# Six layer-1 matmuls, four transposes in a row and one 512-column dense product per step

**Profile.** How to read it: one execution, slowest core, us unless ns; L and a number is a source line. 1 busy time by engine, 2 the same in 40 slices (tenths; PEclk the granted TensorE clock), 3 DMA queues, 4 the chain that set the end, 5 groups by cost and what they waited for, 6 DMA issues and landing times.

```text
span 370.4 us, 6825 instructions
## 1 busy us (share of the span) xinstructions
PE 358.5 (97%) x2172; PEld 281.7 (76%) x2172; DVE 227.3 (61%) x868; ACT 271.4 (73%) x539; POOL 214.5 (58%) x243
## 2 busy tenths in 40 slices
PE   6989799999999999999999999999999999999896
PEld 4767577777777777777777777777777777777675
DVE  4335545545555555655557766677766777777774
ACT  5588997888888778776787676776766766666635
POOL 6777777777777736757466667367765566000000
PEclk9999999999999999999999999999999999999999
DMA  5788787766777746666556576366667479200000
GB/s 153 191 243 252 230 296 219 211 190 190 217 200 204 220 119 169 184 185 190 166 162 180 157 216 205 104 188 185 183 161 215 117 164 169 55 2 2 0 2 0
DMA packets 22449, 60.17 MB, mean 162 GB/s; under 512 B 4962, under 2 KB 5346, under 8 KB 22416
## 3 DMA queue, kind: packets, MB, share of 16 engines
q0 software_dynamic: 13312, 44.42, 44.1%
q1 hardware_dynamic: 8960, 15.33, 14.0%
q10 hardware_dynamic: 144, 0.01, 0.0%
HBM read 58.95 MB, written 0.79 MB: 161 GB/s over the span
## 4 chain that ended last, share of the span: by engine, by line
PE 89%; ACT 5%; DVE 3%; issue 2%; DMA 1%; SPq 0%; ACTq 0%
PE acc L738 64%; PE xps L696 11%; PE xps L719 10%; ACT xhi L445 1%; PE xps L806 1%; PE xps L672 1%; ACT kept L383 1%; DVE xlo L582 1%; DMA kept<-small 1%; ACT xps L434 1%; PE acc L752 1%; ACT kept L385 1%; ACT dense L420 1%; PE acc L831 1%; DVE product L566 0%
## 5 line engine op out<-in xcount | busy, mean ns | idle before, releaser
L356 POOL DMA_INDIRECT gath<-table,idx x208 | 206.4, 992 | 68.9 <-issue 58.4
L582 DVE TENSOR_TENSOR xlo<-xps,xhi 128x512 fp32r<-128x512 f32 x167 | 115.3, 691 | 127.8 <-ACT xhi L445 127.3
L434 ACT ACTIVATE xps<-xps 128x512 f32<-128x512 f32 x170 | 99.4, 585 | 77.2 <-PE xps L696 76.6
L738 PE MATMUL acc<-xhi,whi 128*128 128x512 f32 x334 | 141.0, 422 | 2.1 <-DVE xlo L582 2.1
L738 PE MATMUL acc<-xlo,whi 128*128 128x512 f32 x334 | 139.8, 419 | 0.0
L738 PE MATMUL acc<-xhi,wlo 128*128 128x512 f32 x334 | 131.9, 395 | 0.0
L719 PE MATMUL xps<-identr,gathr 128*128 128x128 f32 x624 | 124.1, 262 | 0.6 <-ACT xps L434 0.6
L445 ACT CAST xhi<-xps 128x512 fp32r<-128x512 f32 x167 | 99.0, 593 | 5.8 <-PE xps L719 5.8
L719 PEld LDWEIGHTS xps<-identr,gathr 128*128 128x128 f32 x624 | 86.9, 141 | 8.6 <-issue 1.3
L696 PE MATMUL xps<-xd,dense 126*128 126x256 bf16 x340 | 79.3, 286 | 1.8 <-DVE xlo L582 1.8
L738 PEld LDWEIGHTS acc<-xlo,whi 128*128 128x128 f32 x334 | 62.7, 188 | 19.1
(11 more groups left out here) (77 smaller groups left out, 130.8 us busy)
## 6 DMA issues: line engine op xcount, KB each, us to landing
wraw<-w1t SPq DMA_DIRECT2D x43, 256.0 KB, 3.7
gath<-table,idx POOLq DMA_INDIRECT x208, 3.8
dense<-parts SPq DMA_DIRECT2D x27, 84.0 KB
parts<-dense SPq DMA_DIRECT2D x3, 255.7 KB, 4.0
dense<-d SPq DMA_DIRECT2D x1, 511.4 KB, 5.9
kept<-small SPq DMA_DIRECT2D x1, 140.0 KB, 2.7
w<-w2t SPq DMA_DIRECT2D x1, 128.0 KB, 6.8
kept<-xs SPq DMA_DIRECT2D x1, 104.0 KB, 2.1
```

Source lines behind the costliest of these rows:

```text
L356: nc.gpsimd.indirect_dma_start(gath[:, f % NA, t, :], None, table, bass.IndirectOffsetOnAxis(ap=idx[:, f, t:t + 1], axis=0)).then_inc(gath ...
L434: nc.scalar.activation(xps[u % NPS][:], xps[u % NPS][:], ACT.Relu).then_inc(relu_done, 1)
L582: nc.vector.tensor_tensor(x_at(xlo, late_lo, u), xps[u % NPS][:], x_at(xhi, late_hi, u).bitcast(f32), ALU.subtract).then_inc(lo_done, 1)
L738: ins = nc.tensor.matmul(acc[t][g][:], weights, moving, start=(kt == 0 and term == 0), stop=(kt == NKT - 1 and term == 2))
```

**Starting point.**

| what | value |
|---|---|
| time, median of 3 runs | 371.26 us (370.42 to 371.9) |
| the profiled execution: time, span | 372.17 us, 370.4 us |
| TensorE busy, granted clock | 358.5 us (97%), 0.998 |
| ScalarE busy; VectorE busy | 271.4 us (73%); 227.3 us (61%) |
| ScalarE busy in 30 to 40 us, in 40 to 50 us, in 80 to 120 us | 9.56 us, 9.20 us, 33.64 us |
| TensorE waits between 24 and 46 us in its timeline | 1.51, 0.90, 0.65 and 0.90 us |
| TensorE wait for a `tails` copy at 351 us | 1.00 us |
| fourth gather of field 0: issued at | 7.78 us |
| a gather: spacing of two issues, median from issue to landing | about 1.26 us, 3.8 us |
| `xhi` rounding (L445), second `kept` copy at 34.99 us (L385) | 593 ns, 790 ns |

**Computes.**

```python
# B=1024 rows, F=26 fields, V=26000, D_EMB=16, H1=256, H2=128, 13 dense features, float32
X = X_sparse + offsets
fm1 = jnp.sum(fm1_emb[X], axis=1) + bias + X_dense @ fm1_dense_W.T + fm1_dense_b
E = emb_tables[:, X, :]
A = jnp.transpose(E, (1, 0, 2, 3))                    # B x 26 x 26 x 16
fm2 = jnp.einsum('bijd,ij->b', A * jnp.swapaxes(A, 1, 2), triu_mask)[:, None]
dnn = A.reshape(B, F * F * D_EMB)                      # B x 10816
dnn = dnn + relu(X_dense @ dense_W.T + dense_b)
h = relu(_bn(dnn @ W1.T + b1, g1, beta1))              # B x 256
h = relu(_bn(h @ W2.T + b2, g2, beta2))                # B x 128
return sigmoid(fm1 + fm2 + h @ Wout.T + bout)
```

**Patch.** One order of work for every step.

Every step is now six layer-1 matmuls, then the four transposes of one unit, then one dense product of 512 columns. The transposes run three units ahead from step 8 on. The `tails` copies are taken at the time of a field's first unit, with a semaphore of their own; the second `kept` copy of fields 0 to 6 moves from ScalarE to VectorE; the three splits of the remaining dense weights are cut into halves spread over six steps. The warm-up matmuls ahead of the first transposes go from 30 to 10.

```diff
-REST_PART = (6, 8, 10)
-REST_REM = (7, 9)
+REST_FROM = 7
+KEPT_DVE = 7
+KEPT2_FIRST = (0, 3)
 EARLY_STEPS = 8
...
+def turned_in(s):
+    units = [s + 2] if s < EARLY_STEPS else [s + 2, s + 3] if s == EARLY_STEPS else [s + 3]
+    return [u for u in units if 0 <= u < NU]
...
-    out = []
-    if v == 3:
-        out += [(0, 0), (0, 1)]
+    out = [(0, g) for g in range(2) if v == 3 + 2 * g]
     for f, t in fm2_tiles(v - 1):
-        if (t + 1) % HALF == 0:
+        if (t + 1) % HALF == 0 and f < F - 1:
             out.append((f, t // HALF))
     return out
+def first_units(u):
+    kt, g = UNITS[u]
+    kind, f, q = TILES[kt]
+    if kind == "field":
+        return [(f, g)] if q == 0 and (f % NTAIL or f == 0) else []
+    return [(q, g)] if q < F else []
...
+        HALVES = (slice(0, D1C // 2), slice(D1C // 2, D1C))
...
+        def kept2_count(f):
+            return 2 * (min(f, KEPT_DVE - 1) + 1)
...
-                sp.wait_ge(part_ready, j + 1)
+                sp.wait_ge(part_ready, 2 * (j + 1))
...
+                    pool.wait_ge(tails_done, 2 * (old + 1))
                     pool.wait_ge(keep_done, keep_count(old))
+                    if old < KEPT_DVE:
+                        pool.wait_ge(kept2_done, kept2_count(old))
...
-                last = nc.scalar.copy(tails[:, tiles, f % NTAIL, :], gath[:, f % NA, tiles, TAIL:ROW])
                 if f < SQ:
                     last = nc.scalar.copy(kept[:, tiles, f, :, :], src[:, :, SQ:F, :])
-                    if f + 1 < SQ:
+                    if KEPT_DVE <= f < SQ - 1:
                         last = nc.scalar.copy(kept[:, tiles, f + 1:SQ, f, :], src[:, :, f + 1:SQ, :])
-                elif f + 1 < F:
+                else:
                     c = f - SQ
                     last = nc.scalar.copy(kept[:, tiles, c + 1:SQ, c, :], src[:, :, f + 1:F, :])
                 last.then_inc(keep_done, 1)
+            def keep_tails(f, g):
+                tiles = slice(g * HALF, (g + 1) * HALF)
+                nc.scalar.copy(tails[:, tiles, f % NTAIL, :], gath[:, f % NA, tiles, TAIL:ROW]).then_inc(tails_done, 1)
...
-                if s + D_AHEAD < NU and not -T_AHEAD < s < EARLY_STEPS:
+                if s + D_AHEAD < NU and not -T_AHEAD < s <= EARLY_STEPS:
                     make_relu(s + D_AHEAD)
-                if 0 <= s + T_AHEAD < NU:
-                    make_hi(s + T_AHEAD)
-                if -T_AHEAD < s < EARLY_STEPS:
+                for u in turned_in(s):
+                    make_hi(u)
+                if -T_AHEAD < s <= EARLY_STEPS:
                     make_relu(s + D_AHEAD)
                 while chunk < NCH and max(0 if chunk else 1 - D_AHEAD, 2 * KPC * chunk - W_AHEAD) <= s:
                     make_whi(chunk)
                     chunk += 1
-                if s in REST_PART:
-                    rest_part(REST_PART.index(s))
+                if 0 <= s - REST_FROM < 2 * PARTS:
+                    j, h = divmod(s - REST_FROM, 2)
+                    rest_part(j, HALVES[h])
+                for u in turned_in(s):
+                    for f, g in first_units(u):
+                        keep_tails(f, g)
                 for f, g in keeps_at(s + T_AHEAD):
                     keep(f, g)
...
+            def keep2(f, g):
+                tiles = slice(g * HALF, (g + 1) * HALF)
+                src = gath[:, f % NA, tiles, 0:ROW].rearrange("p b (t d) -> p b t d", d=D_EMB)
+                dve.wait_ge(gathered[f % NA][g], 16 * HALF * (f // NA + 1))
+                if f == 0:
+                    dve.wait_ge(turned, len(GROUPS))
+                nc.vector.tensor_copy(kept[:, tiles, f + 1:SQ, f, :], src[:, :, f + 1:SQ, :]).then_inc(kept2_done, 1)
...
-                if s + T_AHEAD < NU:
-                    make_lo(s + T_AHEAD)
+                for u in turned_in(s):
+                    make_lo(u)
                 while chunk < NCH and max(0, 2 * KPC * chunk - LO_AHEAD) <= s:
                     make_wlo(chunk)
                     chunk += 1
-                if s in REST_REM:
-                    rest_rem(REST_REM.index(s))
+                if 1 <= s - REST_FROM <= 2 * (PARTS - 1):
+                    j, h = divmod(s - REST_FROM - 1, 2)
+                    rest_rem(j, HALVES[h])
+                if s in KEPT2_FIRST:
+                    keep2(0, KEPT2_FIRST.index(s))
                 if s + T_AHEAD < NU:
                     for f, t in fm2_tiles(s + T_AHEAD):
                         multiply(f, t)
+                        if (t + 1) % HALF == 0 and f < KEPT_DVE:
+                            keep2(f, t // HALF)
...
-            def dense_product(j, half):
+            def dense_product(j):
                 kt, g = UNITS[j]
-                if half == 0:
-                    if j == 0:
-                        pe.wait_ge(x_ready, 1)
-                        pe.wait_ge(dense_ready, 1)
-                    if j == 3:
-                        pe.wait_ge(x_ready, 2)
-                        pe.wait_ge(dense_ready, 3)
-                    piece, first = divmod(kt - D_FIRST // P, D_PIECE // P)
-                    if g == 0 and piece >= 0 and first == 0:
-                        pe.wait_ge(dense_in, 16 * PARTS * (piece + 1))
-                    if j >= NPS:
-                        pe.wait_ge(lo_done, j - NPS + 1)
-                n = HB // 2
-                cols = slice(half * n, (half + 1) * n)
-                at = g * HB + half * n
-                ins = nc.tensor.matmul(xps[j % NPS][:, cols], dense[0:SPLIT_K, kt * P:(kt + 1) * P],
-                                       xd[0:SPLIT_K, at:at + n], start=(half == 0), stop=(half == 1),
-                                       skip_group_check=True)
-                if half == 1:
-                    ins.then_inc(d_done, 1)
+                if j == 0:
+                    pe.wait_ge(x_ready, 1)
+                    pe.wait_ge(dense_ready, 1)
+                if j == 3:
+                    pe.wait_ge(x_ready, 2)
+                    pe.wait_ge(dense_ready, 3)
+                piece, first = divmod(kt - D_FIRST // P, D_PIECE // P)
+                if g == 0 and piece >= 0 and first == 0:
+                    pe.wait_ge(dense_in, 16 * PARTS * (piece + 1))
+                if j >= NPS:
+                    pe.wait_ge(lo_done, j - NPS + 1)
+                nc.tensor.matmul(xps[j % NPS][:], dense[0:SPLIT_K, kt * P:(kt + 1) * P], xd[0:SPLIT_K, g * HB:(g + 1) * HB],
+                                 start=True, stop=True, skip_group_check=True).then_inc(d_done, 1)
...
-                        pe.wait_ge(keep_done, keep_count(b - 1) - 1 + g)
+                        pe.wait_ge(tails_done, 2 * b - 1 + g)
...
-            def dense_products(j):
-                dense_product(j, 0)
-                dense_product(j, 1)
             def transposes(j):
                 for q in range(HALF):
                     transpose(j, q)
             def step(j):
-                u, v = j + D_AHEAD, j + T_AHEAD
-                if v < NU:
-                    transpose(v, 0)
-                if u < NU:
-                    dense_product(u, 0)
-                if v < NU:
-                    transpose(v, 1)
-                if u < NU:
-                    dense_product(u, 1)
-                if v < NU:
-                    transpose(v, 2)
-                layer1(j, 0, 1)
-                if v < NU:
-                    transpose(v, 3)
-                layer1(j, 1, 6 if j < NU - LATE else 3)
+                layer1(j, 0, 6 if j < NU - LATE else 3)
+                for v in turned_in(j):
+                    if v > T_AHEAD:
+                        transposes(v)
+                if j + D_AHEAD < NU:
+                    dense_product(j + D_AHEAD)
             pe.wait_ge(ident_ready, 1)
             stay_warm(12, xps[NPS - 1])
             for bank in range(len(GROUPS)):
                 turn(bank)
             for j in range(3):
-                dense_products(j)
-            stay_warm(30, xps[NPS - 1])
+                dense_product(j)
+            stay_warm(10, xps[NPS - 1])
             for j in range(3):
                 transposes(j)
-            dense_products(3)
-            for j in range(EARLY_STEPS):
-                layer1(j, 0, 6)
-                if j:
-                    transposes(j + T_AHEAD)
-                dense_products(j + D_AHEAD)
-            for j in range(EARLY_STEPS, NU):
+            dense_product(3)
+            for j in range(NU):
                 step(j)
```

More of the change, by code:

```diff
@@ L252, in recommender @@
         prod_done, keep_done, fm1_done = sem("prod_done"), sem("keep_done"), sem("fm1_done")
+        tails_done, kept2_done = sem("tails_done"), sem("kept2_done")
         acc_done = [[sem(f"acc_done{t}{g}") for g in range(2)] for t in range(NHT)]
@@ L262, in keep_count @@
         def keep_count(f):
-            return 2 * (f + 1)
+            return 2 * (min(f, F - 2) + 1)
+        def kept2_count(f):
+            return 2 * (min(f, KEPT_DVE - 1) + 1)
         @block.sync
@@ L412, in take_x, with rest_part @@
```

(13 more changed lines are left out.)

**After the run.** New time over old: 0.9627, so faster.

| | before | after |
|---|---|---|
| time, median of 4 runs each | 371.44 us (370.42 to 371.9) | 357.53 us (357.18 to 358.09) |
| the profiled execution: time, span | 372.17 us, 370.4 us | 358.09 us, 356.3 us |
| first layer-1 matmul | 15.20 us | 13.18 us |
| step 17, first layer-1 matmul | 53.85 us | 49.81 us |
| mean step from 17 to 164 | 1.992 us | 1.921 us |

The ratio is 0.9627, with a 95% interval of 0.9607 to 0.9648. Steps are counted from 0, one unit each; a mean step is the distance of two starts, divided by the 147 steps between them.

A forecast was written before the change was run, and what follows sets the result against it. The prediction took TensorE as the bound from step 8 on, by how often it can start the same work. Its sum was 371.3 - 14 - 4.5 - 1 + 1.5 = 353.3 us; it forecast 353.5 us, range 347.5 to 360.5 us.

The forecast's parts named there:

- The gain per step: TensorE's steps from step 8 on: the new order and one weight load fewer save 0.09 us each, 14 us over some 154.
- one weight load fewer: Dense product of each interleaved step: one 512-column product in place of two halves saves perhaps 0.02 us more, by estimate.
- The start, 4.5 us: TensorE up to 46 us: waits behind ScalarE's copy blocks broken up and fewer warm-ups, together 4.5 us saved.
- fewer warm-ups: Ahead of the first transposes: 20 warm-ups fewer bring only about 1 us, as the fourth gather lands late.
- ScalarE's blocks: Between 24 and 46 us: TensorE waits 4.0 us in four places behind ScalarE copy blocks, which the change breaks up.
- a bound of 6 us on the gain: At the start: gathers of fields 2 and 3, spaced by 1.26 us, cap the gain at some 6 us.
- The end, 1 us: TensorE's wait of 1.0 us for the last tails copy goes, saving 1 us.
- The short slack of the relu, 1.5 us: Relu between dense product and transposes: about 1.4 us of layer-1 matmuls, over 3 before; stalls in fields 7 to 12 cost 1.5.
- The strongest case against: Some 50 kept-copy blocks each delay relu and TensorE 0.5 us: 25 us, about 376 us; slower by over 0.5%: chance 0.04.

**Why the prediction was right in its direction and range, and 4 us too low.**

The kernel went from 371.4 to 357.5 us; the prediction said 353.5 us, with 347.5 to 360.5 as its range. The main cause is the one it named. TensorE was the bound, and the same work issued in one order, six layer-1 matmuls, four transposes, the dense product, takes 1.921 us per step where the interleaved order took 1.992. With the old order from step 8 on, its two halves and its lead of two units, put back into the changed kernel it took 367.04 us: the order is worth 9.5 of the 13.9 us. In the two profiled executions that is 10.5 us in the steps from 17 to 164, less 1.4 us at the end, where the old order was quicker. The second cause is the spread of ScalarE's copies: with them back in their blocks the changed kernel took 361.31 us, so that the spread is worth 3.8 us there.

- **The gain per step, mis-sized: the step of the prediction that failed.** The prediction took 0.09 us over 154 steps, 14 us: 0.08 from the distance between two single steps, 1.99 and 1.91 us, and up to 0.02 as an estimate for one weight load fewer. The runs show 0.071 us over the 147 steps from 17 to 164, 10.5 us (over 154 it would be 10.9 us). The weight load cost next to nothing: with the dense product in two halves, one behind the other, the mean step is 1.924 us, 0.003 more (the time was 358.68 us, 1.2 us more by the medians, with ranges that overlap). By the Trainium skill, "TensorE: Matmul & The Clock Gate", section "LDWEIGHTS (loading the stationary operand)", a load takes the columns over 1.2 GHz; for 128 columns that makes 107 ns, an estimate. The trace is in line with it: a load of the bf16 weights of the dense product lasts 98 ns on average in the kernel before. The loads of layer 1 last 188 to 196 ns in the changed kernel, but such loads overlap: in the kernel before two of them start 0.11 us apart.

```profile
203.54 0.19 PEld L738 LDWEIGHTS acc<-xlo,whi 128*128 128x128 f32 x1
203.65 0.19 PEld L738 LDWEIGHTS acc<-xhi,wlo 128*128 128x128 f32 x1
```

- **Where the old order lost its time.** The prediction took the difference from two kinds of step and didn't say where in a step it sits. With the fourth transpose of each step moved from between two layer-1 matmuls to ahead of them, the kernel before took 366.11 us, with a mean step of 1.953 us. So 0.039 us came from one transpose between two 512-column matmuls, and 0.032 us is left. Neither the two halves (0.003 us) nor the lead (1.920 us with two units) explains it, which leaves transposes and dense halves in turn; that alone was not tried, and why such a switch costs time stays open. The traces give a hint and no more: ahead of the weight loads of the dense halves the loading side of TensorE is idle for 30.3 us in the kernel before and for 30.1 us with the fourth transpose moved, where the halves still alternate with transposes, and for 0.3 us with the two halves one behind the other.
- **The start, 4.5 us: the size right (4.0 us), its parts not.** Step 17 starts at 49.81 us instead of 53.85. For fewer warm-ups the prediction counted 1 us, and for ScalarE's blocks the rest. Put back one at a time, the changes give back far less than 4.0 us: with 30 warm-ups again the changed kernel took 357.92 us, and step 17 started 0.1 us later, though the first layer-1 matmul came 1.9 us later; with the copies back in their blocks step 17 started 1.15 us later; with the old order from step 8 on it started 0.1 us earlier. The parts overlap, so they can't be added. Waits of 0.37, 0.80 and 0.76 us for gathered rows take up what is saved ahead of them as long as the copies are spread. With the copies in their blocks the first layer-1 matmul was 1.9 us and step 8 2.0 us earlier than in the kernel before (13.29 us against 15.20, 30.83 against 32.83), so there the earlier start was still in hand at step 8. What each change brings alone in the kernel before was not tried. The prediction had the gathers as a bound of 6 us on the gain; in the changed kernel TensorE waits for them at a gain of 4.0. Two of its readings were off, without weight for the sum. It gave the 30 warm-ups as 3.7 us, which is the distance to the next matmuls; the trace shows them with 3.91 us. And it let TensorE never wait for long from step 8 on, while three of the four early waits, 0.90, 0.65 and 0.90 us between 37 and 46 us, come after step 8.
- **The end, 1 us: not kept.** The wait for the last tails copy is gone, and in the old order with the early tails copies the end is 1.1 us shorter (6.32 us from the start of step 164 to the matmuls left for after the last step, against 7.46). In the changed kernel it is 7.74 us. The last six steps have three matmuls ahead of their transposes, too few to cover the relu. The timeline of TensorE and ScalarE there:

```profile
333.58 0.59 PE L781 MATMUL acc<-xhi,whi 128*128 128x512 f32 x1
...
333.97 0.58 ACT L463 ACTIVATE xps<-xps 128x512 f32<-128x512 f32 x1 [0.35 <-PE xps L742]
...
334.24 0.40 PE L781 MATMUL acc<-xhi,wlo 128*128 128x512 f32 x1
...
334.70 0.51 PE L762 MATMUL xps<-identr,tailsr 128*128 128x128 f32 x4
```

The relu ahead of them ends at 333.97 + 0.58 = 334.55 us, and only then, at 334.70, the transposes start, 0.46 us after the last matmul where 0.23 is usual. Three such places, with 0.38, 0.46 and 0.45 us, make 0.6 us of the 1.4 us between 7.74 and 6.32. The rest comes behind them, where the layer 1 of the last units waits for remainders (0.30 us at 338.01 us); no run takes the two apart, and with two units ahead everywhere, the relu with more slack, the end took 8.50 us. In all, the end took back the 1 us and 0.3 us more.

- **The short slack of the relu, 1.5 us: a real mechanism, about half the size.** From step 18 on five steps of the changed kernel last 2.02 to 2.28 us instead of 1.92, together 0.8 us more (they are within the 0.071 us per step above). With the copies back in their blocks such steps lasted up to 2.55 us, and at 42.84 us the relu had held TensorE up by 1.50 us at once. The strongest case against, 0.5 us at each of 50 blocks, didn't come. The prediction said that fields 7 to 12 still have both copies on ScalarE; by the change it is fields 7 to 11, as field 12 has no second copy.
- **The third unit of lead** was taken as given. It isn't needed: with two units ahead everywhere, and the rounding ahead of the relu on ScalarE, one execution took 358.49 us at a mean step of 1.920 us.

The sum, as measured: 371.4 - 10.5 (steps 17 to 164) - 4.0 (up to step 17) + 0.3 (the end) = 357.2 us, against 357.5.

**What to carry to other kernels.**

On an engine that hardly ever waits, the order of its instructions is itself a cost: compare the start distances of two stretches of the same trace that do the same work in different orders, as averages over many steps, before trusting a difference of two single steps. Changes that meet at the same limit can't be priced by taking them back one at a time. Time saved ahead of a paced stream of transfers can turn into a wait for it, so find the last point at which the stream is waited for and count no gain beyond it. And when a producer's lead is rearranged, look at the short steps at the end too: a slack of six matmuls is three there.

**What the runs showed of the hardware.**

TensorE's clock fell after the early wait in one of the profiled executions. It is that of the changed kernel with the dense product in two halves, where the 10 warm-ups ran earlier, at 7.51 us, and the wait for gathered rows was longer. TensorE's timeline of it, and then its windows (stretch us, length, busy time of each engine with instructions, granted clock, DMA share, GB/s):

```profile
7.51 1.26 PE L722 MATMUL xps<-ident 128*128 128x256 bf16 x10
11.13 1.56 PE L769 MATMUL xps<-identr,gathr 128*128 128x128 f32 x12 [2.36 <-DMA gath<-table,idx]
...
13.16 0.77 PE L788 MATMUL acc<-xhi,whi 128*128 128x512 f32 x1
13.72 0.63 PE L788 MATMUL acc<-xlo,whi 128*128 128x512 f32 x1
```

```profile
10.00:11.00 1.00, 0.00 (x0) 0.00 (x0) 0.00 (x0) 0.00 (x0) 0.69 (x2) 1.00 0.30 118
...
12.00:13.00 1.00, 1.00 (x8) 0.66 (x6) 0.68 (x1) 0.98 (x3) 0.95 (x1) 0.50 0.80 127
...
15.00:16.00 1.00, 1.00 (x7) 0.68 (x6) 0.00 (x0) 0.10 (x1) 0.70 (x2) 1.00 0.73 262
```

TensorE was without work for 2.36 us up to 11.13 us. The granted clock was still 1.00 from 10 to 11 us, and from 12 to 13 us it was 0.50, the 1.2 GHz level, and layer-1 matmuls started 0.4 to 0.6 us apart (13.16, 13.72) instead of 0.23. At 15 to 16 us it was 1.00 again. By the Trainium skill, "TensorE: Matmul & The Clock Gate", section "Part 1: The HAM clock gate (the "warmup" mystery)", the lower level is the default and idleness leads back to it; this trace agrees, with 0.50 after the idle 2.36 us. Step 0 lasted 2.46 us instead of 1.49. By step 17, at 49.32 us, the loss was gone: TensorE had less to wait for gathers at 20 to 30 us, and the last gather of field 3 was issued at 43.94 us, 0.85 us earlier than in the changed kernel, so that there was no wait at 49 us. So in the changed kernel the 20 warm-ups less brought no time, and left room for a wait that long. In the profiled execution of the changed kernel itself the granted clock stayed at 1.00 from 8 to 16 us.
